# Where each head's coefficient of the second softmax is computed: on POOL for blocks 1 to 3, or on DVE for all blocks

## The chip, the cores and the metric

The kernel runs on the 8 cores of one Trainium2 chip. Each core takes one of the 8 sequences (512 tokens of 128 features) and the cores do not talk to each other. The metric is the device time of the slowest core in microseconds; lower is better. Engines are named as in the profile: PE (TensorE), DVE (VectorE), ACT (ScalarE), POOL (GpSimd), SP (SyncE, here a DMA queue).

## The reference

A transformer layer with differential attention and a mixture of experts. What matters here is the attention: each of 16 heads has two causal softmaxes over the same queries, and the second one is subtracted with a weight per head.

```python
attn_exp = jax.nn.softmax(s1, axis=-1)
attn_noise = jax.nn.softmax(s2, axis=-1)
lam = jax.nn.sigmoid(lambda_logit)[None, :, None, None]
attn = attn_exp - lam * attn_noise
denom = jnp.maximum(jnp.sum(jnp.abs(attn), axis=-1, keepdims=True), 1e-06)
attn = attn / denom
out = jnp.einsum('bhqk,bhkd->bhqd', attn, v)
...
x = x + _layernorm(_L0_attn_ref(_layernorm(x, axis=-1), ...), axis=-1)
x = x + _layernorm(_L0_ffn_ref(_layernorm(x, axis=-1), ...), axis=-1)
```

The FFN that follows routes each token to 2 of 8 experts and adds a shared expert; the kernel computes all experts and weighs them.

## The kernel before

**Blocks, heads and ticks.** A core's 512 queries are four blocks of 128 (block 0 to 3). Because of the causal mask, block j has 128·(j+1) keys. A head of a block is one unit of work, 64 in all, numbered u = 16·block + head. The program is written as a software pipeline in ticks t: at tick t every engine does its step for head u = t − lag, so the order on each engine is fixed by hand, with semaphores between engines. In one tick PE makes scores (L919, mask added at L922) for head t and transposes of head t − 5 (L1008), ACT makes the exponentials of head t (L529, whose accumulated sums go to `Z`), DVE makes the row maxima `nm` one fill ahead (L686), and the value product follows at t − 7 (L1032).

**The coefficient.** The kernel forms ex1·1 + ex2·negc instead of two normalised softmaxes: `negc` = −lam·Z1/Z2 for each query row, a 128x1 column, and the final division by the sum of absolute values takes out the common factor. It takes a reciprocal of Z2 into `rz` and one multiplication into `negc`; both have four slots. For block 0, DVE does it for two heads at once (L817, L818, L840). For blocks 1 to 3 POOL does it (L472, a power of −1, and L473), head by head, at tick u + 2 (`LAG_C`), as soon as ACT has made the head's exponentials (`s_free`).

**The combination.** The combination `ex` (called x in semaphores) is written over the first exponential. DVE does it in one instruction (L807) at tick u + 3. In blocks 2 and 3 every odd head but the last (15 heads: 33, 35, ... 61) is done by POOL in two instructions at tick u + 2, right behind its coefficient: `scaled` (L481) and `ex` (L483). PE transposes it at tick u + 5.

**What else is in POOL's queue.** POOL is also the engine of every 1/sqrt(variance + eps) of the layer norms (`inv_std`: L445 `ve`, L446 `rstd`, for the kinds att, x1 and out), and of the accumulation of the expert outputs into `yacc` (L501, L502). Per tick its order is: `inv_std` steps, the coefficient, the combination if the head is POOL's, then `yacc`. DVE waits for these: `aon` and `n2` (L614) for `rstd_att` and `rstd_x`, the statistics `bst_out` (L607) for `yacc`, and the final normalisation of `yacc` (L614) for `rstd_out`.

**DVE's tick.** Row maxima for the next fills, `act` (L794, the gate of one FFN item), the combination of head t − 3, `gact` (L827), and between them `short_steps(p)` for p = 0 to 4, single steps of the norms and of the routing (L655 to L676), which a table places. The FFN items of a block are spread over the ticks of the next blocks.

## Time and profile before

| what | us |
|---|---|
| time before, three runs | 242.91, 243.76, 244.52 (median 243.76) |
| profiled execution: span of the slowest core | 247.2 |
| profiled execution: spans of the 8 cores | 243.2 to 247.2 |
| busy PE, DVE, ACT, POOL | 186.8, 164.2, 132.5, 103.5 |
| last load of `k_stack` lands, attention of block 1 goes on | about 84 |
| last combination of head 63 ends, no attention scores left | about 195 |

The profiled execution has no time of its own beside its span; the span of its slowest core is 3.4 us above the median of the timed runs. The program has three parts: up to about 84 us the chain of waits runs through the DMAs that lay out q and k, from 84 to 195 us the four engines work side by side on attention and the FFN of earlier blocks, and after 195 us the FFN of the last block is left, mostly on PE. A row of the timeline gives a start and a duration; on DVE the durations of neighbours overlap by some 0.08 us, so what an operation costs its queue is the distance from its start to the next one's.

### The profile page before, as it was taken

To read this page: it belongs to the slowest core of one execution; us is meant where nothing else is said; L and a number is where in the kernel's file an instruction comes from. 1 tells how busy PE (TensorE), PEld (TensorE's weight loads), DVE (VectorE), ACT (ScalarE), POOL (GpSimd) and SP (SyncE) were. 2 spreads that over 40 slices of the span, in tenths; PEclk is the share of its full clock that TensorE was granted. 3 is DMA by queue.
4 is the path that set the end of the run, shared out by engine and by line. 5 is a ranking of instruction groups with operands and counts; after the bars stand their busy time and mean duration, and the time that the engine had idled before them with its cause. 6 is when DMAs were issued, how large, how long until landed. Compare 5 with 4: busy or idle time off the path is not lost.

```text
span 247.2 us, 5446 instructions; the slowest of 8 cores (243.2 to 247.2 us)
## 1 busy us (share of the span) xinstructions
PE 186.8 (76%) x1403; PEld 143.4 (58%) x1404; DVE 164.2 (66%) x450; ACT 132.5 (54%) x440; POOL 103.5 (42%) x203
## 2 busy tenths in 40 slices
PE   5499980344264459879898997989989589999991
PEld 1235440212142237558676785867878379999981
DVE  2634892252535178998789799888899607758662
ACT  0412881182526155766999997799898313231110
POOL 3700500050502047656658888884886301222101
PEclk9999995555555575999999999999999778888887
DMA  3960521111173400000000000000000000000000
GB/s 97 270 229 0 149 79 76 78 79 76 79 185 102 119 4 0 0 4 0 5 0 4 1 3 0 15 3 0 3 3 1 3 11 0 3 3 0 3 11 12
DMA packets 8106, 10.55 MB, mean 43 GB/s; under 512 B 620, under 2 KB 7084, under 8 KB 8076
## 3 DMA queue, kind: packets, MB, share of 16 engines
q1 hardware_dynamic: 7788, 9.87, 12.9%
q10 hardware_dynamic: 288, 0.34, 0.4%
q8 instruction: 12, 0.20, 0.3%
q14 instruction: 18, 0.15, 0.2%
HBM read 8.76 MB, written 1.44 MB: 41 GB/s over the span
## 4 chain that ended last, share of the span: by engine, by line
PE 33%; issue 14%; SPq 14%; DMA 11%; DVE 11%; POOL 10%; ACT 3%; POOLq 1%; DVEq 1%; ACTq 0%
DMA k_stack<-qk_parts 9%; PE H L988 8%; SPq L381 7%; PE S L988 5%; SPq L387 4%; PE OB L1032 3%; PE OB L1054 3%; POOL rz L472 3%; DVE nm L686 2%; PE S L919 2%; SPq L374 2%; PE S L1054 2%; DMA xin<-x 2%; PE XB L1008 2%; PE S L913 2%
## 5 line engine op out<-in xcount | busy, mean ns | idle before, releaser
L686 DVE TENSOR_REDUCE nm<-S 128x1 f32<-128x384 f32 (+3 forms) x88 | 54.6, 634 | 39.4 <-PE S L922 39.1
L529 ACT ACTIVATE ex<-S,nm 128x128 f32<-128x128 f32 (+3 forms) x128 | 67.1, 544 | 20.0 <-DVE nm L686 20.0
L919 PE MATMUL S<-k_stack,q_stack 72*128 72x256 bf16 (+2 forms) x96 | 32.3, 374 | 39.6 <-DMA k_stack<-qk_parts 31.3
L472 POOL TENSOR_TENSOR rz<-Z,minus_one 128x1 f32<-128x1 f32 x48 | 27.5, 572 | 42.9 <-ACT ex L529 42.6
L919 PEld LDWEIGHTS S<-k_stack,q_stack 72*128 72x128 bf16 x96 | 9.9, 109 | 51.3 <-issue 50.0
L560 ACT COPY xT<-XB 128x512 f32<-128x512 f32 (+2 forms) x45 | 23.7, 526 | 25.8 <-PE XB L1008 25.6
L988 PE MATMUL H<-n2T,w1s 128*128 128x128 f32 x160 | 27.4, 297 | 3.1 <-DVE gact L827 2.7
L529 ACT ACTIVATION_READ_ACCUMULATOR ex<-S,nm 128x1 f32 x128 | 28.2, 220 | 0.0
L1008 PE MATMUL XB<-ident,ex 128*128 128x128 f32 x148 | 26.8, 300 | 1.5 <-DVE ex L807 1.2
L807 DVE SCALAR_TENSOR_TENSOR ex<-ex,negc 128x128 f32<-128x128 f32 (+3 forms) x49 | 26.2, 547 | 1.0 <-POOL negc L473 0.4
L545 ACT ACTIVATE th<-H 128x256 f32<-128x256 f32 x40 | 15.8, 394 | 20.0 <-PE H L988 20.0
L988 PEld LDWEIGHTS H<-n2T,w1s 128*128 128x128 f32 x160 | 22.3, 202 | 6.6 <-issue 4.7
L988 PE MATMUL H<-n2T,w3s 128*128 128x128 f32 x160 | 25.7, 286 | 0.0
L922 PE MATMUL S<-maskb,identb 128*128 128x128 bf16 (+2 forms) x87 | 24.0, 276 | 0.0
L988 PEld LDWEIGHTS H<-n2T,w3s 128*128 128x128 f32 x160 | 22.4, 203 | 0.0
L473 POOL TENSOR_SCALAR negc<-Z,rz,nlam 128x1 f32<-128x1 f32 x48 | 18.6, 387 | 8.8 <-POOL rz L472 8.8
L1008 PEld LDWEIGHTS XB<-ident,ex 128*128 128x128 f32 x148 | 20.0, 158 | 3.8 <-issue 2.8
L794 DVE SCALAR_TENSOR_TENSOR act<-th,H 128x256 f32<-128x256 f32 x40 | 16.3, 411 | 4.1 <-ACT th L545 3.9
L483 POOL TENSOR_TENSOR ex<-scaled,ex 128x384 f32<-128x384 f32 (+1 forms) x15 | 17.6, 1172 | 2.2
L570 ACT ACTIVATE ex<-ex 128x384 f32<-128x384 f32 (+1 forms) x30 | 18.3, 609 | 0.0
L827 DVE TENSOR_TENSOR gact<-act,H 128x256 f32<-128x256 f32 x40 | 16.2, 414 | 1.5 <-DVE act L794 0.7
L1032 PE MATMUL OB<-xT,vpad 128*32 128x128 f32 x320 | 17.0, 316 | 0.0
(153 smaller groups left out, 312.7 us busy)
## 6 DMA issues: line engine op xcount, KB each, us to landing
k_stack<-qk_parts SPq DMA_DIRECT2D x8, 288.0 KB
w1s<-w SPq DMA_DIRECT2D x1, 1408.0 KB, 9.2
w3s<-w SPq DMA_DIRECT2D x1, 1408.0 KB, 12.4
qk_parts<-parts SPq DMA_DIRECT2D x9, 128.0 KB, 2.6
q_stack<-qk_parts SPq DMA_DIRECT2D x12, 96.0 KB
w2s<-w_full SPq DMA_DIRECT2D x1, 1024.0 KB, 17.9
w2s<-w_rest SPq DMA_DIRECT2D x1, 384.0 KB, 15.3
wp<-wproj ACTq DMA_DIRECT2D x1, 324.0 KB, 3.8
```

What stands on the lines that cost most here:

```text
L472: then_wait(gp.tensor_tensor(rz[:, i:i + 1], Z[:, zb, 1, h:h + 1], minus_one[:, :], ALU.pow))
L473: gp.tensor_scalar(negc[:, i:i + 1], Z[:, zb, 0, h:h + 1], rz[:, i:i + 1], nlam[:, h:h + 1], ALU.mult, ALU.mult).then_inc(negc_ready, 1)
L529: ins = nc.scalar.activation(ex[:, u % EXR, m, 0:N], S[f % RING][:, c * N:(c + 1) * N], ACT.Exp, bias=nm[:, u % NMR, m:m + 1], scale=1.0, ...
L560: nc.scalar.copy(xT[:, grp % 2, u % G:u % G + w, 0:N], xt_banks[xt_bank[unit_of[u]]][:, 0:w * N].rearrange("p (w n) -> p w n", n=N)).then_ ...
L570: nc.scalar.activation(X, X, ACT.Abs, accum_out=sab[:, (u // H) % 2, u % H:u % H + 1]).then_inc(abs_ready, 1)
L686: v.tensor_reduce(dst, src, AX.X, ALU.max, negate=True).then_inc(nm_ready, 1)
L807: v.scalar_tensor_tensor(out=ex[:, buf, 0, 0:N], in0=ex[:, buf, 1, 0:N], scalar=negc[:, u % 4:u % 4 + 1], in1=ex[:, buf, 0, 0:N], op0=ALU. ...
L919: mm(sbank[:, c * N:(c + 1) * N], stacks[0][:, h, j * P:(j + 1) * P], stacks[1 + m][:, h, 0:N], start=(c == 0), stop=False, skip_group_che ...
L922: mm(diagonal, identb[:, :], maskb[:, 0:w, :], start=False, stop=True, skip_group_check=True).then_inc(s_full, 1)
L988: last = mm(hb[:, col:col + P], ws[:, ITEM * i + c, :], n2T[:, b, :], start=True, stop=True)
L1008: last = tr(xt_banks[xt_bank[k]][:, col:col + P], ex[:, u % EXR, 0, c * P:(c + 1) * P], ident[:, :])
L1032: last = mm(OB[QUAD * i:QUAD * (i + 1), g * P:(g + 1) * P], vpad[:, c, G * g + i, :], xT[:, grp % 2, i, c * P:(c + 1) * P], start=(c == 0) ...
```

## The change

POOL no longer computes coefficients. `minus_one` and the two instructions L472 and L473 go (48 of each). DVE computes them for every block: for block 0 still in pairs, now with the reciprocal first; for blocks 1 to 3 one head per tick, with a `reciprocal` after the combination of head t − 3 and a `tensor_scalar` with two column scalars behind `gact`, near the end of tick u + 2. That is 96 instructions more on DVE and 96 fewer on POOL. For the 15 heads whose combination is POOL's, `scaled` now waits for DVE's `negc`, and DVE's `tensor_scalar` waits, where its slot was used by a POOL head four heads earlier, for that combination.

```diff
--- before.py
+++ after.py
@@ -131,8 +131,6 @@
 
     ABS_2, ABS_3 = (1, 1, 1, 1), (1, 1, 1, 1)
     POOL_2, POOL_3 = (0, 1, 0, 1), (0, 1, 0, 1)
-
-    COEF_FROM = 16
 
     NO_DOWN_FIRST = (0, 1, 2, 3, 4, 5, 7, 8, 9, 10)
     NO_DOWN = [NO_DOWN_FIRST] * (NJ - 2) + [(0, 1, 2, 3, 4, 6, 7, 8)] * 2
@@ -250,7 +248,7 @@
         ident, identb = sb("ident", [P, P]), sb("identb", [P, P], BF16)
         maskf, maskb = sb("maskf", [P, P]), sb("maskb", [P, 4, P], BF16)
         headsel, qscale = sb("headsel", [P, G, NG]), sb("qscale", [P, G])
-        minus_half, minus_one = sb("minus_half", [P, 1]), sb("minus_one", [P, 1])
+        minus_half = sb("minus_half", [P, 1])
         zeros = sb("zeros", [P, 512], BF16)
         wp = sb("wp", [P, 5 * D + E])
         lam_in, nlam = sb("lam_in", [P, H]), sb("nlam", [P, H])
@@ -426,7 +424,6 @@
 
 
             gp.memset(minus_half[:, :], -0.5)
-            gp.memset(minus_one[:, :], -1.0)
             gp.memset(ident[:, :], 0.0)
             gp.memset(maskf[:, :], 0.0)
             then_wait(gp.memset(headsel[:, :, :], SCALE))
@@ -465,19 +462,12 @@
                     inv_std("out", b)
 
                 u = t - LAG_C
-                h, zb, i, N, buf = u % H, (u // H) % 2, u % 4, span(u), u % EXR
-                if COEF_FROM <= u < HEADS:
-                    pool.wait_ge(*x_ready(u - 4))
-                    pool.wait_ge(s_free, fill_of[u, 1] + 1)
-                    then_wait(gp.tensor_tensor(rz[:, i:i + 1], Z[:, zb, 1, h:h + 1], minus_one[:, :], ALU.pow))
-                    gp.tensor_scalar(negc[:, i:i + 1], Z[:, zb, 0, h:h + 1], rz[:, i:i + 1], nlam[:, h:h + 1],
-                                     ALU.mult, ALU.mult).then_inc(negc_ready, 1)
-
+                i, N, buf = u % 4, span(u), u % EXR
                 if 0 <= u < HEADS and x_on_pool[u]:
                     used = x_ready(u)[1] - 1
                     if used:
                         pool.wait_ge(x_pool, used)
-                    pool.wait_ge(negc_ready, u - COEF_FROM + 1)
+                    pool.wait_ge(negc_ready, x_ready(u)[1])
                     then_wait(gp.tensor_scalar(scaled[:, 0:N], ex[:, buf, 1, 0:N], negc[:, i:i + 1], 1.0,
                                                ALU.mult, ALU.mult))
                     gp.tensor_tensor(ex[:, buf, 0, 0:N], scaled[:, 0:N], ex[:, buf, 0, 0:N],
@@ -686,7 +676,7 @@
                 v.tensor_reduce(dst, src, AX.X, ALU.max, negate=True).then_inc(nm_ready, 1)
 
             mark = {}
-            sab_mark = rz_mark = negc_mark = 0
+            sab_mark, negc_marks = 0, {}
             proj_bank = (YB, OB, HB[1])
             row_max(0)
             for t in range(TICKS):
@@ -800,22 +790,20 @@
                     if u >= HEADS or x_on_pool[u]:
                         continue
                     N, buf = span(u), u % EXR
-                    if u < COEF_FROM:
-                        after(negc_mark)
-                    else:
-                        dve.wait_ge(negc_ready, u - COEF_FROM + 1)
+                    after(negc_marks[u])
                     v.scalar_tensor_tensor(out=ex[:, buf, 0, 0:N], in0=ex[:, buf, 1, 0:N],
                                            scalar=negc[:, u % 4:u % 4 + 1], in1=ex[:, buf, 0, 0:N],
                                            op0=ALU.mult, op1=ALU.add).then_inc(x_dve, 1)
 
-                taken = [u for u in heads_at(t, LAG_C) if u < COEF_FROM]
+                taken = heads_at(t, LAG_C) if t - LAG_C < H else [u for u in [t - LAG_C] if u < HEADS]
                 if taken:
-                    u, i = taken[0], taken[0] % 4
+                    cu, cw, ci, zb, h = taken[0], len(taken), taken[0] % 4, taken[0] // H % 2, taken[0] % H
                     dve.wait_ge(s_free, fill_of[taken[-1], 1] + 1)
-                    if u == 0:
+                    if cu == 0:
                         after(nlam_mark)
-                    note(v.tensor_tensor(negc[:, i:i + 2], Z[:, 0, 0, u:u + 2], nlam[:, u:u + 2], ALU.mult))
-                    rz_mark = note(v.reciprocal(rz[:, i:i + 2], Z[:, 0, 1, u:u + 2]))
+                    coef_mark = note(v.reciprocal(rz[:, ci:ci + cw], Z[:, zb, 1, h:h + cw]))
+                    if cw == 2:
+                        coef_mark = note(v.tensor_tensor(negc[:, ci:ci + cw], Z[:, zb, 0, h:h + cw], nlam[:, h:h + cw], ALU.mult))
                 short_steps(3)
 
                 for bi in gated:
@@ -836,8 +824,19 @@
                                                     ex[:, u % EXR:u % EXR + w, 0, 0:span(u)],
                                                     AX.X, ALU.add, apply_absolute_value=True))
                 if taken:
-                    after(rz_mark)
-                    negc_mark = note(v.tensor_tensor(negc[:, i:i + 2], negc[:, i:i + 2], rz[:, i:i + 2], ALU.mult))
+                    after(coef_mark)
+                    for n in taken:
+                        if n >= 4 and x_on_pool[n - 4]:
+                            dve.wait_ge(*x_ready(n - 4))
+                    if cw == 2:
+                        ins = v.tensor_tensor(negc[:, ci:ci + cw], negc[:, ci:ci + cw], rz[:, ci:ci + cw], ALU.mult)
+                    else:
+                        ins = v.tensor_scalar(negc[:, ci:ci + 1], Z[:, zb, 0, h:h + 1], rz[:, ci:ci + 1],
+                                              nlam[:, h:h + 1], ALU.mult, ALU.mult)
+                    if x_on_pool[cu]:
+                        ins.then_inc(negc_ready, 1)
+                    else:
+                        negc_marks[cu] = negc_marks[taken[-1]] = note(ins)
 
                 for b, d in downs_at.get(t - 1, ()):
                     dve.wait_ge(*down_made(b, d))
```

What it does to POOL's queue, around heads 49 and 51 (first heads of block 3). Before; the first row belongs to head 49:

```order
L472 TENSOR_TENSOR rz<-Z,minus_one 128x1 [waits x_pool,s_free]
L473 TENSOR_SCALAR negc<-Z,rz,nlam 128x1 [waits pool_order]
L481 TENSOR_SCALAR scaled<-ex,negc 128x512 [waits x_pool,negc_ready]
L483 TENSOR_TENSOR ex<-scaled,ex 128x512 [waits pool_order]
L501 TENSOR_TENSOR yacc<-yacc,yexp 128x128 [waits y_used,y_added]
L501 TENSOR_TENSOR yacc<-yacc,yexp 128x128 [waits pool_order]
L502 TENSOR_TENSOR yacc<-yacc,yexp 128x128 [waits pool_order]
L472 TENSOR_TENSOR rz<-Z,minus_one 128x1 [waits x_dve,s_free]
L473 TENSOR_SCALAR negc<-Z,rz,nlam 128x1 [waits pool_order]
L472 TENSOR_TENSOR rz<-Z,minus_one 128x1 [waits x_pool,s_free]
L473 TENSOR_SCALAR negc<-Z,rz,nlam 128x1 [waits pool_order]
L481 TENSOR_SCALAR scaled<-ex,negc 128x512 [waits x_pool,negc_ready]
```

and now, from head 49's combination on:

```order
L471 TENSOR_SCALAR scaled<-ex,negc 128x512 [waits x_pool,negc_ready]
L473 TENSOR_TENSOR ex<-scaled,ex 128x512 [waits pool_order]
L491 TENSOR_TENSOR yacc<-yacc,yexp 128x128 [waits y_used,y_added]
L491 TENSOR_TENSOR yacc<-yacc,yexp 128x128 [waits pool_order]
L492 TENSOR_TENSOR yacc<-yacc,yexp 128x128 [waits pool_order]
L471 TENSOR_SCALAR scaled<-ex,negc 128x512 [waits x_pool,negc_ready]
L473 TENSOR_TENSOR ex<-scaled,ex 128x512 [waits pool_order]
L442 TENSOR_SCALAR ve_out<-mv_out 128x1 [waits st_out]
L443 TENSOR_TENSOR rstd_out<-ve_out,minus_half 128x1 [waits pool_order]
```

The two instructions of each coefficient are gone, and `scaled` waits for `negc_ready`, which now comes from DVE. The rest has its old order: `yacc` behind head 49's `ex`, `ve_out` and `rstd_out` behind head 51's `ex`.

On DVE, from the end of the tick in which head 49's coefficient is made (t = 51). Before:

```order
L827 TENSOR_TENSOR gact<-act,H 128x256 [waits dve_order,y_full]
L686 TENSOR_REDUCE nm<-S 128x1 [waits s_full]
L607 BN_STATS bst_out<-yacc 128x6 [waits y_added]
L686 TENSOR_REDUCE nm<-S 128x1 [waits s_full]
L794 SCALAR_TENSOR_TENSOR act<-th,H 128x256 [waits th_ready]
L611 BN_AGGR mv_out<-bst_out 128x2 [waits dve_order]
```

and now:

```order
L815 TENSOR_TENSOR gact<-act,H 128x256 [waits dve_order,y_full]
L834 TENSOR_SCALAR negc<-Z,rz,nlam 128x1 [waits dve_order,x_pool]
L676 TENSOR_REDUCE nm<-S 128x1 [waits s_full]
L597 BN_STATS bst_out<-yacc 128x6 [waits y_added]
L676 TENSOR_REDUCE nm<-S 128x1 [waits s_full]
L784 SCALAR_TENSOR_TENSOR act<-th,H 128x256 [waits th_ready]
L804 RECIPROCAL rz<-Z 128x1 [waits s_free]
```

The `negc` of head 49 stands one row maximum ahead of `bst_out`, which waits for the `yacc` that POOL does behind head 49's combination.

Two ticks later, at the place of head 51's coefficient (t = 53), DVE's queue before:

```order
L686 TENSOR_REDUCE nm<-S 128x1 [waits s_full] x2
L794 SCALAR_TENSOR_TENSOR act<-th,H 128x256 [waits th_ready]
L807 SCALAR_TENSOR_TENSOR ex<-ex,negc 128x512 [waits negc_ready]
L827 TENSOR_TENSOR gact<-act,H 128x256 [waits dve_order,y_full]
L614 TENSOR_SCALAR yacc<-yacc,mv_out,rstd_out 128x128 [waits rs_out]
```

and now:

```order
L676 TENSOR_REDUCE nm<-S 128x1 [waits s_full] x2
L784 SCALAR_TENSOR_TENSOR act<-th,H 128x256 [waits th_ready]
L794 SCALAR_TENSOR_TENSOR ex<-ex,negc 128x512 [waits dve_order]
L804 RECIPROCAL rz<-Z 128x1 [waits s_free]
L815 TENSOR_TENSOR gact<-act,H 128x256 [waits dve_order,y_full]
L834 TENSOR_SCALAR negc<-Z,rz,nlam 128x1 [waits dve_order,x_pool]
L604 TENSOR_SCALAR yacc<-yacc,mv_out,rstd_out 128x128 [waits rs_out]
```

The `negc` of head 51 stands directly ahead of the normalisation of `yacc`, which waits for `rs_out`, that is for `rstd_out`, which POOL does behind head 51's combination.

## Rows read from the trace of the kernel before

**Rows 1.** Windows view, slowest core, four stretches: busy us (instructions) per engine.

```profile
core 2: us, PE busy (x) PEld busy (x) DVE busy (x) ACT busy (x) POOL busy (x), PEclk, DMA share, GB/s
84.00:111.00 27.00, 21.37 (x161) 15.67 (x162) 22.01 (x61) 15.51 (x52) 14.79 (x30) 0.79 0.03 9
111.00:128.70 17.70, 16.71 (x162) 13.63 (x161) 14.43 (x38) 15.51 (x53) 10.88 (x18) 1.00 0.01 2
128.70:157.10 28.40, 25.32 (x229) 19.78 (x228) 25.79 (x65) 25.88 (x83) 23.52 (x43) 1.00 0.01 2
157.10:195.00 37.90, 32.43 (x345) 26.76 (x343) 32.94 (x82) 32.47 (x93) 27.41 (x46) 0.99 0.01 4
```

**Rows 2.** Chain of waits between 128.7 and 157.1 us, shares by engine and line.

```profile
by line: issue 36.6%; POOL rz L472 21.2%; POOL scaled L481 11.2%; POOL yacc L501 8.0%; POOL negc L473 7.0%; POOL ex L483 6.6%; POOL rstd_out L446 2.0%; POOL ve_out L445 1.8%; DVE gact L827 1.5%; POOLq L425 1.3%; POOL ve_att L445 0.7%; POOL 
```

**Rows 3.** Groups by form, POOL, 84 to 195 us: busy us, mean ns | idle before.

```profile
L472 POOL TENSOR_TENSOR rz<-Z,minus_one 128x1 f32<-128x1 f32 x38 | 22.0, 578 | 6.2 <-ACT ex L529 6.2
L473 POOL TENSOR_SCALAR negc<-Z,rz,nlam 128x1 f32<-128x1 f32 x38 | 15.0, 394 | 7.0 <-POOL rz L472 7.0
```

**Rows 4.** Timeline, POOL: start us, us, instruction [idle before <-releaser].

```profile
132.18 0.58 POOL L481 TENSOR_SCALAR scaled<-ex,negc 128x384 f32<-128x384 f32 x1 [0.17 <-POOL negc L473]
132.91 1.12 POOL L483 TENSOR_TENSOR ex<-scaled,ex 128x384 f32<-128x384 f32 x1
134.12 0.19 POOL L445 TENSOR_SCALAR ve_x<-mv_x 128x1 f32<-128x1 f32 x1
134.46 0.55 POOL L446 TENSOR_TENSOR rstd_x<-ve_x,minus_half 128x1 f32<-128x1 f32 x1
...
147.23 0.69 POOL L481 TENSOR_SCALAR scaled<-ex,negc 128x512 f32<-128x512 f32 x1 [0.17 <-POOL negc L473]
148.07 1.27 POOL L483 TENSOR_TENSOR ex<-scaled,ex 128x512 f32<-128x512 f32 x1
149.30 1.46 POOL L501 TENSOR_TENSOR yacc<-yacc,yexp 128x128 f32<-128x128 f32 x2
150.90 0.46 POOL L502 TENSOR_TENSOR yacc<-yacc,yexp 128x128 f32<-128x128 f32 x1
```

**Rows 5.** Timeline, DVE, small operations.

```profile
104.29 0.25 DVE L661 TENSOR_SCALAR gtv<-sc,m 128x8 f32<-128x8 f32 x1
104.45 0.22 DVE L662 TENSOR_SCALAR cin<-sc,m 128x8 f32<-128x8 f32 x1
...
143.56 0.15 DVE L655 RECIPROCAL se<-se 128x1 f32<-128x1 f32 x1
143.63 0.67 DVE L686 TENSOR_REDUCE nm<-S 128x1 f32<-128x512 f32 x1
```

**Rows 6.** Timeline, DVE, 147 to 158 us.

```profile
148.46 0.90 DVE L671 SCALAR_TENSOR_TENSOR cum<-cum,eqv 128x8 f32<-128x8 f32 x1
...
151.03 0.68 DVE L686 TENSOR_REDUCE nm<-S 128x1 f32<-128x512 f32 x1
151.63 0.28 DVE L607 BATCH_NORM_STATS2 bst_out<-yacc 128x6 f32<-128x128 f32 x1
...
154.86 1.38 DVE L807 SCALAR_TENSOR_TENSOR ex<-ex,negc 128x512 f32<-128x512 f32 x1
...
157.10 0.35 DVE L614 TENSOR_SCALAR yacc<-yacc,mv_out,rstd_out 128x128 f32<-128x128 f32 x1 [0.53 <-POOL rstd_out L446]
```

**Rows 7.** Timeline, DVE, the three normalisations before the FFN.

```profile
128.34 0.41 DVE L827 TENSOR_TENSOR gact<-act,H 128x256 f32<-128x256 f32 x1
...
130.13 0.41 DVE L614 TENSOR_SCALAR aon<-YB,mv_att,rstd_att 128x128 f32<-128x128 f32 x1
...
133.18 0.38 DVE L827 TENSOR_TENSOR gact<-act,H 128x256 f32<-128x256 f32 x1
...
135.20 0.34 DVE L614 TENSOR_SCALAR n<-x,mv_x,rstd_x 128x128 f32<-128x128 f32 x1
...
177.54 0.35 DVE L614 TENSOR_SCALAR n<-x,mv_x,rstd_x 128x128 f32<-128x128 f32 x1 [0.69 <-POOL rstd_x L446]
```


## The prediction

> **What bounds the kernel now.** I read the windows view first, to see which engine has slack in which stretch. Only 84 to 195 us can change much, since before it DMAs set the pace and after it no coefficient is left. There DVE is busy 22.0 of 27.0 us, 14.4 of 17.7, 25.8 of 28.4 and 32.9 of 37.9 [rows 1]: 15.8 us free in all, 2.6 of them between 128.7 and 157.1, where ACT (25.9) and PE (25.3) are as full. The chain of waits of that stretch says something else at first sight: almost every share is POOL's, with rz and negc alone 28% and much of the 36.6% of "issue" standing between POOL's instructions [rows 2]. The reader is to see that a chain names one path that leaves no gap, not how far the next path is behind. The timeline of DVE tells that: at the end of the chain, at 157.10, DVE had waited for POOL 0.53 us and no more [rows 6]. So POOL and DVE run level here, and what counts is DVE's queue, which is in order: its work plus its waits.
>
> **The change part by part.**
>
> *POOL loses work.* Of 48 coefficients, 38 (heads 26 to 63) fall behind 84 us; they cost POOL 22.0 + 15.0 us of busy time and 7.0 us between the two instructions [rows 3], 44 us or some 1.1 us a head. Nothing of this is a gain by itself: it is worth what others waited for POOL. In the hot stretch that is the 0.53 us above, and DVE operations that were held while POOL ran.
>
> *DVE gets work.* A reciprocal of one column takes its queue 0.07 us (143.56 to 143.63); a `tensor_scalar` with a column scalar takes 0.16 us (104.29 to 104.45), measured at 8 elements, for one element I take 0.14 [rows 5]. That is 0.21 us a head. The wait for the reciprocal costs nothing where `gact` stands between, which is so in most ticks. Bounds for a head: 0.14, if the reciprocal falls into the gap between `act` and `gact`, and 0.37, the two full durations (0.15 and 0.22) with nothing overlapped. By stretches: 16 heads in 84 to 128.7, 3.4 us beside 8.3 us of free DVE time, of which I take 0.6 as lengthening; 10 heads in 128.7 to 157.1, 2.1 us; 12 heads behind, of which the last two stand in front of a wait for `yacc` that is there anyway, 2.1 us.
>
> *DVE operations that POOL held.* L671, a 128x8 operation on two SBUF inputs, started at 148.46 and took 0.90 us; it ended at 149.36, just as POOL's `ex` (148.07 for 1.27 us) ended [rows 4, 6]. L807 took 1.38 us at 154.86 [rows 6], against some 0.74 for its like. Now POOL's combination starts at the end of DVE's odd ticks and runs through the even ones, which have no L807 in blocks 2 and 3, and head 49's no longer lies beside L671. I take back 1.4 us in the hot stretch (0.75 and 0.65).
>
> *A new wait, and what is queued behind it.* This is the main term. Before, POOL made its coefficient as soon as ACT's sums were there and ran its combination at once, often ahead of DVE. Now `scaled` can't start before DVE has reached its `negc`, at the end of tick u + 2. Everything behind `scaled` in POOL's queue waits too, and at five places that is something which DVE itself needs within a few instructions. The price of the POOL piece, counted from the start of DVE's `negc`: 0.22 us for it [rows 5] and 0.17 for the hand-over (what `scaled` waits behind POOL's own negc [rows 4], taken for DVE's too), so 0.4. Then from `scaled` to the next instruction 1.94 us at 384 columns and 2.07 at 512; then either `ve` and `rstd`, 0.34 + 0.55, or three additions of `yacc`, 2.06 as measured with some hold in it (149.30 to 151.36), I take 1.7 to 2.0 [rows 4]; and 0.1 back to DVE. So 3.3 us for a norm behind 384 columns, 3.45 behind 512, 4.3 for `yacc` behind 512. Against that stands what DVE does meanwhile:
>
> 1. `aon` of block 1, behind head 41: from the end of `gact` (0.33 behind 128.34) to 130.13 DVE had 1.45 us of work [rows 7], with the new instructions 1.66: stands 1.6 us.
> 2. `n2` of block 1, behind head 43: 133.18 to 135.20 less `gact`, 1.7 us [rows 7], with `negc` 1.84: stands 1.4 us.
> 3. `bst_out` of block 0, behind head 49: one row maximum (151.03 to 151.63, 0.60 [rows 6]) and `negc`, 0.74: stands 3.5 us. Before it did not wait at all.
> 4. `yacc` of block 0, behind head 51: nothing but `negc` lies between, 0.14: stands 3.3 us, in place of 0.53 [rows 6], so 2.8 more.
> 5. `n2` of block 2, behind head 57: two row maxima of 0.60 and `negc`, 1.34: stands 2.1 us in place of 0.69 [rows 7], 1.4 more.
>
> Behind each of them wait DVE's next row maxima, for these ACT's exponentials, for these PE's score banks, and DVE's own `gact` and with it PE's next FFN items: all four engines. Bounds of this term: 10.7 us if each wait counts in full, and nothing if POOL somehow ran ahead. DVE's free time in the hot stretch is the least that can close: 2.6 less 0.53, 2.1 us, which I take as closed completely.
>
> *What stays.* PE's transposes take head u at tick u + 5. POOL's combination now ends some 2.5 us behind the end of tick u + 2, about one tick, so two are left. The slot waits of the new `tensor_scalar` (head n − 4) are for combinations two ticks old. The order of ACT, PE and SP is as before.
>
> *The sum.* 84 to 128.7: +0.6. 128.7 to 157.1: 1.6 + 1.4 + 3.5 + 2.8 = 9.3, plus 2.1, less 1.4, less 2.1, is +7.9. 157.1 to 195: 1.4 + 2.1 less 1.1 of the 5.0 us free there, +2.4. Together +10.9. While DVE stands for over 3 us twice, ACT and PE finish all they have, and waits that DVE had for them just behind may go too; I take 0.9 off for it: +10.0. For the profiled execution that is 247.2 to 257.2 us of span; it lay 3.4 us over the median of the timed runs, and the stretches are alike in both, so the forecast is 243.8 + 10 = 253.8 us. The likeliest case's own range is 250 to 257.5: a quarter to a third of the stalls hidden on one side, 0.37 us a head and nothing hidden on the other.
>
> **The rivals.**
>
> *Faster: POOL's relief counts.* For it speaks the chain of waits, POOL from 128.9 to 157.0. If POOL's coefficients were what held this stretch and its queue got ahead, the stretch would shrink to DVE's work: 25.8 less 1.4 plus 2.1, 26.5 us in place of 28.4, and 0.7 us of the wait at 177.54 would go: −2.6, or 241.2 us. It decides if the combination, though it starts later, is off POOL's queue before the norms are asked for. Against it stands the order: at places 3 and 4 one instruction or none lies between DVE's `negc` and the wait.
>
> *No change: the stalls are absorbed.* DVE's new waits fall where ACT or PE set the pace, and DVE catches up in its free time. For it: ACT is as busy as DVE from 128.7 to 157.1. Against it: DVE has 2.1 us free there, and the waits add 9.3. Time by it: free time of all stretches takes the added work and all but 1 us of the stalls, 244.8.
>
> *Slower still: the new `tensor_scalar` is itself held.* It reads three SBUF columns, and L671 shows an operation of 8 columns held 0.75 us by POOL [rows 6]. If each of the 38 waits for what POOL runs, some 0.15 us on average (a fifth of that hold), 5.7 us are added: 259.5. Against it: at the end of an even tick POOL's combination has mostly ended, 2.5 us behind a tick of about 2.6.
>
> By the Trainium skill, "SBUF — State Buffer", section "Who interferes with whom", a `tensor_scalar` from SBUF to SBUF can enter a mode that takes the port pair shared with GpSimd, and whoever comes second is blocked for the whole instruction; a DVE operation with two SBUF inputs is blocked by a GpSimd operation that reads SBUF. The held L671 agrees with the second half; for the first half at one column no row here speaks. By that rule the last rival is possible, and the reciprocal, with one input, would never be held.
>
> **How the numbers follow.** Likeliest 0.74 (253.8), held `tensor_scalar` 0.12 (259.5), absorbed 0.08 (244.8), faster 0.06 (241.2). The range 247 to 258 leaves out faster and absorbed and most of the held case, about 2 in 10. Within 1% is 241.3 to 246.2, about what a measurement of this kernel can tell from no change: 0.07 with nearly all of the absorbed case. Slower by over 1%: 0.87. Faster by over 1%: 0.06.
>
> **What would show it.** In the profile after: L472 and L473 gone from POOL; DVE with 96 more short instructions, 8 to 14 us of busy time over all; DVE's waits for POOL's `yacc` and `rstd` in the view of waits with five new places, 3.5 and 3.3 us the longest (`bst_out` and `yacc` of block 0), and POOL's `scaled` waiting for DVE's `negc`. The stretch from 128.7 us to the first output block's normalisation would be some 36 us long instead of 28.4. I am wrong if DVE waits less than 5 us for POOL in all, or if it does wait 10 us and the time is within 1%. If `negc` on DVE lasts over 0.4 us on average, the last rival is at work.

## The result and the profile after

| | us, median (lowest to highest) |
|---|---|
| before, four runs on the same chip | 243.99 (242.91 to 244.52) |
| after, four runs | 258.31 (258.22 to 263.74) |
| after / before | 1.0589, 95% interval 1.0557 to 1.0622 |
| profiled execution of after: its time, span of the slowest core | 258.38, 256.8 |

The change makes the kernel 5.9% slower, 14.3 us. Forecast were 10.0 us (253.8, range 247 to 258), so the sign was right and the time lies just outside the range. The kernel before takes 243.9 to 249.3 us on the chips used below, so the runs are told as ratios to before on their own chip. In some executions the cores of one die show a lower clock and the time is longer (the 263.74 here); the ratios leave these out, and of the profiles below only that of "the ten other heads later" is of such an execution.

The page's first line for the slowest core (busy us, share of the span, instructions):

```profile
PE 189.0 (74%) x1404; PEld 144.9 (56%) x1404; DVE 172.6 (67%) x546; ACT 133.6 (52%) x440; POOL 57.0 (22%) x106
```

POOL fell from 103.5 us to 57.0, DVE rose from 164.2 to 172.6: the work moved as announced. The slowdown is not in these sums. DVE's timeline has it, at exactly the five places of the prediction:

```profile
133.34 0.41 DVE L604 TENSOR_SCALAR aon<-YB,mv_att,rstd_att 128x128 f32<-128x128 f32 x1 [1.59 <-POOL rstd_att L443]
...
140.07 0.40 DVE L604 TENSOR_SCALAR n<-x,mv_x,rstd_x 128x128 f32<-128x128 f32 x1 [1.59 <-POOL rstd_x L443]
...
150.38 0.76 DVE L647 TENSOR_SCALAR sc<-sc,se 128x8 f32<-128x8 f32 x1
...
156.06 0.27 DVE L834 TENSOR_SCALAR negc<-Z,rz,nlam 128x1 f32<-128x1 f32 x1
156.24 0.68 DVE L676 TENSOR_REDUCE nm<-S 128x1 f32<-128x512 f32 x1
160.31 0.29 DVE L597 BATCH_NORM_STATS2 bst_out<-yacc 128x6 f32<-128x128 f32 x1 [3.38 <-POOL yacc L492]
...
164.79 0.27 DVE L834 TENSOR_SCALAR negc<-Z,rz,nlam 128x1 f32<-128x1 f32 x1
168.78 0.35 DVE L604 TENSOR_SCALAR yacc<-yacc,mv_out,rstd_out 128x128 f32<-128x128 f32 x1 [3.71 <-POOL rstd_out L443]
...
192.00 0.34 DVE L604 TENSOR_SCALAR n<-x,mv_x,rstd_x 128x128 f32<-128x128 f32 x1 [2.17 <-POOL rstd_x L443]
```

Each bracket behind a releaser is time in which DVE stood for POOL: 1.59, 1.59, 3.38, 3.71 and 2.17 us, where the rows of before had nothing, nothing, nothing, 0.53 and 0.69 [rows 6, 7]. That is 11.2 us more. The row to see is the pair 164.79 and 168.78: between the `negc` of head 51 and the normalisation that waits there is no other work of DVE. POOL's timeline shows what it did in the two long waits:

```profile
150.11 1.00 POOL L473 TENSOR_TENSOR ex<-scaled,ex 128x384 f32<-128x384 f32 x1
156.50 0.69 POOL L471 TENSOR_SCALAR scaled<-ex,negc 128x512 f32<-128x512 f32 x1 [5.39 <-DVE negc L834]
157.34 1.26 POOL L473 TENSOR_TENSOR ex<-scaled,ex 128x512 f32<-128x512 f32 x1
158.56 1.05 POOL L491 TENSOR_TENSOR yacc<-yacc,yexp 128x128 f32<-128x128 f32 x2
159.75 0.45 POOL L492 TENSOR_TENSOR yacc<-yacc,yexp 128x128 f32<-128x128 f32 x1
165.24 0.69 POOL L471 TENSOR_SCALAR scaled<-ex,negc 128x512 f32<-128x512 f32 x1 [5.03 <-DVE negc L834]
166.07 1.27 POOL L473 TENSOR_TENSOR ex<-scaled,ex 128x512 f32<-128x512 f32 x1
...
167.77 0.55 POOL L443 TENSOR_TENSOR rstd_out<-ve_out,minus_half 128x1 f32<-128x1 f32 x1
```

`scaled` starts 0.44 us behind the start of DVE's `negc` (156.06, 164.79), then `ex`, and only then what DVE waits for. As `negc` itself lasts 0.27 us, the hand-over is 0.17 us, as long as behind POOL's own `negc` [rows 4]. The hand-over from DVE is thus not the loss; the loss is the place of `negc` in DVE's queue.

DVE's groups from 84 to 212 us (count, busy us, mean ns, idle before):

```profile
L834 DVE TENSOR_SCALAR negc<-Z,rz,nlam 128x1 f32<-128x1 f32 x39 | 10.5, 269 | 0.8 <-DVE rz L804 0.4
L794 DVE SCALAR_TENSOR_TENSOR ex<-ex,negc 128x512 f32<-128x512 f32 x9 | 6.7, 740 | 0.0
L804 DVE RECIPROCAL rz<-Z 128x1 f32<-128x1 f32 x39 | 6.1, 156 | 0.0
```

The new `negc` lasts 0.27 us and takes its queue 0.18 (156.06 to 156.24), where the prediction took 0.14. L794, the L807 of before, lasts 0.74 on average; the instruction of 1.38 us [rows 6] is gone.

What was not foreseen is in PE's columns. Windows of the slowest core (columns as in [rows 1]; the third figure from the right is the granted clock, as a share of full speed):

```profile
core 6: us, PE busy (x) PEld busy (x) DVE busy (x) ACT busy (x) POOL busy (x), PEclk, DMA share, GB/s
155.00:160.00 5.00, 2.87 (x20) 1.73 (x18) 1.93 (x7) 2.34 (x8) 3.07 (x5) 1.00 0.00 0
160.00:165.00 5.00, 2.79 (x13) 2.54 (x14) 4.67 (x14) 3.46 (x11) 0.21 (x1) 0.58 0.00 0
165.00:170.00 5.00, 5.00 (x21) 4.16 (x20) 1.18 (x4) 1.40 (x4) 2.70 (x4) 0.50 0.00 2
```

From 160 to 170 us the clock is near 0.5, the lower of its two levels, where in the kernel before it had been 1.00 or 0.99 between 128.7 and 195 us [rows 1]. From 165 to 170 us PE is busy all the time, at half speed, while DVE stands. The clock also falls from 140 to 150 us, behind places 1 and 2 (0.88 and 0.78 in the same view). PE's timeline shows what came before:

```profile
156.81 0.61 PE L987 MATMUL H<-n2T,w3s 128*128 128x128 f32 x4
...
162.21 0.59 PE L918 MATMUL S<-k_stack,q_stack 72*128 72x512 bf16 x1 [3.83 <-ACT ex L519]
...
163.65 1.06 PE L987 MATMUL H<-n2T,w3s 128*128 128x128 f32 x4
...
165.89 4.32 PE L1053 MATMUL YB<-w2s,gact 128*128 128x128 f32 x16
...
171.30 0.61 PE L987 MATMUL H<-n2T,w3s 128*128 128x128 f32 x4
```

PE had stood 3.83 us for ACT, which had no row maximum from the waiting DVE. Behind that, four FFN matmuls take 1.06 us in place of 0.61, and the 16 matmuls of L1053 take 4.32. By 171.30 they take 0.61 again.

To compare runs I use the distance on DVE from the start of the combination of head 32 (the first with 384 columns) to that of head 63 (the last with 512). It holds all five places and neither the start nor the end of the program. The source view of the combination's line has both in one row, as the first and the last start. Before, core 2:

```profile
L807 DVE SCALAR_TENSOR_TENSOR ex<-ex,negc x17: 525/720/1380, 106.8 to 194.1; 128x512 f32<-128x512 f32 x9, 128x384 f32<-128x384 f32 x8
```

After, core 6:

```profile
L794 DVE SCALAR_TENSOR_TENSOR ex<-ex,negc x17: 525/719/746, 107.9 to 210.0; 128x512 f32<-128x512 f32 x9, 128x384 f32<-128x384 f32 x8
```

87.3 and 102.1 us. Over the eight cores the median is 87.1 before (87.0 to 87.9) and 102.1 after (100.4 to 102.5): 15.0 us, so all of the slowdown lies here.

### The profile page after: what moved, and what is told of

It reads as the page before. It is cut to its first block, busy times and chain, and to the rows that moved or that the text cites. A ratio compares the mean times of both kernels' runs of the same rounds, so it can differ in the third digit from the quotient of the medians.

```text
span 256.8 us, 5412 instructions; the slowest of 8 cores (252.9 to 256.8 us)
## 1 busy us (share of the span) xinstructions
PE 189.0 (74%) x1404; PEld 144.9 (56%) x1404; DVE 172.6 (67%) x546; ACT 133.6 (52%) x440; POOL 57.0 (22%) x106
## 4 chain that ended last, share of the span: by engine, by line
PE 41%; SPq 13%; issue 12%; DMA 11%; DVE 10%; POOL 6%; ACT 4%; DVEq 1%; POOLq 0%; ACTq 0%
PE H L987 11%; DMA k_stack<-qk_parts 9%; SPq L379 7%; PE S L918 4%; PE S L987 4%; SPq L385 4%; PE OB L1031 4%; PE YB L1053 3%; PE XB L1007 3%; PE OB L1053 3%; SPq L372 2%; ACT ex L519 2%; DVE nm L676 2%; DMA xin<-x 2%; PE S L1053 2%
## 5 line engine op out<-in xcount | busy, mean ns | idle before, releaser
L918 PE MATMUL S<-k_stack,q_stack 72*128 72x256 bf16 (+2 forms) x96 | 33.5, 388 | 44.9 <-DMA k_stack<-qk_parts 31.6
L987 PE MATMUL H<-n2T,w1s 128*128 128x128 f32 x160 | 28.8, 307 | 1.3 <-DVE gact L815 0.9
L1007 PE MATMUL XB<-ident,ex 128*128 128x128 f32 x148 | 28.5, 315 | 0.4 <-ACT xT L550 0.3
L987 PE MATMUL H<-n2T,w3s 128*128 128x128 f32 x160 | 26.6, 293 | 0.0
L987 PEld LDWEIGHTS H<-n2T,w1s 128*128 128x128 f32 x160 | 23.5, 211 | 5.3 <-issue 3.7
L471 POOL TENSOR_SCALAR scaled<-ex,negc 128x384 f32<-128x384 f32 (+1 forms) x15 | 9.5, 635 | 71.9 <-DVE negc L834 71.9
L794 DVE SCALAR_TENSOR_TENSOR ex<-ex,negc 128x128 f32<-128x128 f32 (+3 forms) x49 | 23.9, 501 | 0.6
L987 PEld LDWEIGHTS H<-n2T,w3s 128*128 128x128 f32 x160 | 23.3, 210 | 0.0
L1007 PEld LDWEIGHTS XB<-ident,ex 128*128 128x128 f32 x148 | 21.5, 167 | 2.7 <-issue 1.6
L473 POOL TENSOR_TENSOR ex<-scaled,ex 128x384 f32<-128x384 f32 (+1 forms) x15 | 16.9, 1124 | 2.2
L784 DVE SCALAR_TENSOR_TENSOR act<-th,H 128x256 f32<-128x256 f32 x40 | 16.3, 412 | 1.4 <-ACT th L535 1.4
L1053 PE MATMUL YB<-w2s,gact 128*128 128x128 f32 (+2 forms) x104 | 15.6, 305 | 1.5 <-DVE aon L604 1.5
## 6 DMA issues: line engine op xcount, KB each, us to landing
w3s<-w SPq DMA_DIRECT2D x1, 1408.0 KB, 12.5
```

Source lines behind the costliest of these rows:

```text
L794: v.scalar_tensor_tensor(out=ex[:, buf, 0, 0:N], in0=ex[:, buf, 1, 0:N], scalar=negc[:, u % 4:u % 4 + 1], in1=ex[:, buf, 0, 0:N], op0=ALU. ...
L918: mm(sbank[:, c * N:(c + 1) * N], stacks[0][:, h, j * P:(j + 1) * P], stacks[1 + m][:, h, 0:N], start=(c == 0), stop=False, skip_group_che ...
L987: last = mm(hb[:, col:col + P], ws[:, ITEM * i + c, :], n2T[:, b, :], start=True, stop=True)
L1007: last = tr(xt_banks[xt_bank[k]][:, col:col + P], ex[:, u % EXR, 0, c * P:(c + 1) * P], ident[:, :])
L1053: last = mm(products[:, i * D:(i + 1) * D], gact[0:rows, ch, :], w2s[0:rows, ch, :], start=(c == 0), stop=(c == len(groups[e]) - 1))
```

## The experiments

Two theories stood after the result. By the first (order) the time goes into DVE's five waits, because POOL's combination now hangs on a late place in DVE's queue and POOL's norms and `yacc` stand behind it. By the second (work) it goes into DVE's 96 more instructions. A third (clock) came up with the windows above. "Distance" is that from head 32 to head 63, median of eight cores. The kernel before has a distance from the first chip alone (87.1), so differences of distance between runs of different chips are good to about 1.5 us, which is how far the changed kernel itself differs (100.6 to 102.1).

| run | ratio to before (95%) | distance, us |
|---|---|---|
| the change again, two chips | 1.0479 (1.0409 to 1.0548), 1.0543 (1.0502 to 1.0584) | 100.6, 100.9 |
| all POOL combinations a tick later | 1.0053 (1.0025 to 1.0080) | 89.2 |
| before, with DVE's added work only | 1.0125 (1.0059 to 1.0190) | 89.3 |
| before, with the added wait only | 1.0382 (1.0341 to 1.0423) | 98.0 |
| heads 49, 51 later | 1.0229 (1.0177 to 1.0280) | 94.5 |
| heads 41, 43, 57 later | 1.0274 (1.0197 to 1.0351) | 97.0 |
| the ten other heads later | 1.0485 (1.0424 to 1.0546) | 101.0 |
| coefficient early in the tick | 1.0271 (1.0226 to 1.0315) | 92.5 |
| PE kept busy, two chips | 1.0490 (1.0455 to 1.0526), 1.0472 (1.0438 to 1.0505) | 99.9, 99.8 |
| before, same matmuls of zeros | 1.0294 (1.0243 to 1.0344) | 94.1 |
| split coefficients, two chips | 0.9947 (0.9922 to 0.9972), 0.9921 (0.9889 to 0.9954) | 85.7, 85.7 |

**All POOL combinations one tick later.** The edit to after, in POOL's block:

```diff
-                u = t - LAG_C
+                u = t - LAG_X
```

> The changed kernel, but POOL runs its combination of head u one tick later in its queue (t - 3 in place of t - 2), so that the norm steps and the additions of yacc that stood behind the combinations of heads 41, 43, 49, 51 and 57 now stand ahead of them; the work of every engine is the same. Order theory (DVE stands at five places because POOL's queue is held by a combination that waits for DVE's negc): the five waits, 12.4 us in the trace of the changed kernel, go, the time is 246 to 249 us, that is 2 to 5 us over the kernel before. Work theory (96 more instructions on DVE are what costs): no change, 258 us. Held theory (DVE's tensor_scalar blocked by POOL): 255 to 260 us, since the collisions only move.

All of DVE's added work stays, and the order alone changes: `scaled` now stands where DVE's `negc` is a tick old, and the norms and `yacc` of that tick go first. The distance is 89.2 us, 11.4 to 12.9 less than in the changed kernel on its three chips. The time is 0.5% over before, where the order theory expected 2 to 5 us over it. DVE's waits for POOL between 84 and 200 us (total, times, longest), core 3:

```profile
DVE bst_out L597 <- POOL yacc L492: 1.1, 1, 1.1
...
```

The 3.38, 3.71, 1.59 and 2.17 of the five places are gone from the view. So the work theory falls as the main cause.

**DVE's added work alone.** Before, with an unused reciprocal and `tensor_scalar` per head at the places of after (into `rz2`, `negc2`), POOL as before:

```diff
+                    extra_mark = note(v.reciprocal(rz2[:, ci:ci + 1], Z[:, zb, 1, hh:hh + 1]))
...
+                    note(v.tensor_scalar(negc2[:, ci:ci + 1], Z[:, zb, 0, hh:hh + 1], rz2[:, ci:ci + 1],
+                                         nlam[:, hh:hh + 1], ALU.mult, ALU.mult))
```

> The kernel before, with POOL doing all it did, and DVE in addition making a reciprocal and a tensor_scalar per head of blocks 1 to 3 at the places of the changed kernel, into columns that nobody reads (work added, result unused). Order theory: it shows the price of DVE's work alone, 38 heads behind 84 us by 0.21 us less what its free time takes, +3 to +6 us. Work theory: +12 us or more. Held theory: negc-like instructions of over 0.35 us on average and +7 us or more.

2.2 us more distance for 31 heads at 0.25 us, 7.8 us of queue: most of the work went into free time. On the two cores that kept the clock at 1.00 nearly all through it is 1.1 us (88.2 and 88.3). The time is 1.25% longer, 3.1 us, at the low end of the 3 to 6 that were expected. This run also settles the rival of the held `tensor_scalar`. Two rows of core 2, and the group (84 to 200 us):

```profile
141.40 0.99 POOL L484 TENSOR_TENSOR ex<-scaled,ex 128x384 f32<-128x384 f32 x1
...
141.41 0.27 DVE L846 TENSOR_SCALAR negc<-Z,rz,nlam 128x1 f32<-128x1 f32 x1
```

```profile
L846 DVE TENSOR_SCALAR negc<-Z,rz,nlam 128x1 f32<-128x1 f32 x39 | 10.4, 266 | 0.7
```

The `negc` at 141.41 starts while POOL's `ex` runs and takes the usual 0.27 us. So do 24 to 26 of the 39 on each core: they start inside an instruction of POOL, and none takes over 0.28. On this core six of them start inside its `ex`; most of the others start inside POOL's own one-column work.

**The added wait alone.** Before, POOL still computing every coefficient, but its combination waits for a memset of one column that DVE does at the old end of tick u + 2:

```diff
                     pool.wait_ge(negc_ready, u - COEF_FROM + 1)
+                    pool.wait_ge(reached, x_ready(u)[1])
...
+                if 0 <= t - LAG_C < HEADS and x_on_pool[t - LAG_C]:
+                    v.memset(token[:, :], 0.0).then_inc(reached, 1)
```

> The kernel before, with POOL's coefficients and all its work, but the combination of each of POOL's 15 heads also waits for a signal that DVE gives with one tiny memset at the place where the changed kernel has its negc. Order theory: the five waits come back, +9 to +13 us, 253 to 257 us, the more so as POOL's queue also holds the coefficients of the next heads behind the wait. Work theory: 15 memsets of some 0.07 us, at most +1 us.

10.9 us of distance with none of the coefficients moved, and 3.8% of time (9 to 13 us were expected; it is 9.5). DVE's waits for POOL on core 3 from 84 to 200 us, first in the kernel before, then in this run:

```profile
DVE bst_out L607 <- POOL yacc L502: 1.6, 1, 1.6
DVE n L614 <- POOL rstd_x L446: 0.7, 1, 0.7
DVE yacc L614 <- POOL rstd_out L446: 0.5, 1, 0.5
DVE ex L807 <- POOL negc L473: 0.3, 1, 0.3
DVE aon L614 <- POOL rstd_att L446: 0.2, 1, 0.2
```

```profile
DVE bst_out L610 <- POOL yacc L505: 5.3, 2, 3.4
DVE n L617 <- POOL rstd_x L448: 3.8, 2, 2.2
DVE yacc L617 <- POOL rstd_out L448: 3.4, 1, 3.4
DVE aon L617 <- POOL rstd_att L448: 2.5, 3, 1.6
DVE ex L810 <- POOL negc L475: 1.3, 2, 1.0
```

The same places as in after, by nearly the same amounts (3.4, 2.2, 3.4, 1.6 the longest), and some smaller ones: 16.3 us in all against 3.3, so 13.0 us of added waits for 10.9 us of distance. In these 10.9 us there is also a loss of clock, behind place 3 and again behind place 5:

```profile
150.00:155.00 5.00, 3.22 (x17) 2.79 (x17) 4.13 (x11) 3.81 (x12) 2.07 (x5) 0.73 0.00 2
...
180.00:185.00 5.00, 2.43 (x12) 2.15 (x13) 4.56 (x12) 2.00 (x6) 1.80 (x5) 0.81 0.00 0
```

Every core of this run lost 3.4 us of full clock within the distance (the length of each stretch times one minus its clock, summed); before, six cores lost none and two 1.7. This run and the last give 10.9 + 2.2 = 13.1 us, against 13.4 to 15.0 for the change itself, whose cores lost 5.1 to 10.3.

**Which places.** The change once more, and three kernels that move single combinations one tick later in POOL's queue (`LATE` differs):

```diff
-                u = t - LAG_C
-                i, N, buf = u % 4, span(u), u % EXR
-                if 0 <= u < HEADS and x_on_pool[u]:
+                LATE = (49, 51)
+                for u in [t - LAG_X, t - LAG_C]:
+                    if not (0 <= u < HEADS and x_on_pool[u] and (u in LATE) == (u == t - LAG_X)):
+                        continue
+                    i, N, buf = u % 4, span(u), u % EXR
```

> The changed kernel once more, so that the three next to it are read against it on one chip. All theories: a ratio of 1.04 to 1.06 to the kernel before. DVE's waits for POOL at the five places 1.6, 1.6, 3.4, 3.7 and 2.2 us.

> The changed kernel, but POOL's combinations of heads 49 and 51 stand one tick later in POOL's queue, behind yacc and behind rstd_out (places 3 and 4). Order theory: the two waits of 3.4 and 3.7 us go, the rest stays, 6 to 7 us less than the changed kernel if what a wait costs is its own length; 8 to 11 us less if DVE's waits for PE's scores just behind each (1.2 and 0.8 us) come from it too, which is my theory of why the free time did not close. Rival, that many waits all over the queue cost the time and not these places: under 3 us less.

> The changed kernel, but the combinations of heads 41, 43 and 57 one tick later in POOL's queue, behind the rstd that DVE asks for (places 1, 2 and 5, waits of 1.6, 1.6 and 2.2 us). Order theory: 4 to 6 us less than the changed kernel. Rival, that the short waits fall into free time and only the two long ones count: under 2 us less.

> The changed kernel, but the combinations of the ten other POOL heads (33, 35, 37, 39, 45, 47, 53, 55, 59, 61) one tick later in POOL's queue. Nothing that DVE asks for soon stands behind them. Order theory: within 1.5 us of the changed kernel. Rival, that the late combinations cost by coming late to PE's transposes or by running beside DVE's work: 3 us or more away from it, in either direction.

DVE's waits for POOL with 49 and 51 late, and then with 41, 43 and 57 late (core 2, 84 to 200 us):

```profile
DVE n L606 <- POOL rstd_x L443: 3.8, 2, 2.2
...
DVE aon L606 <- POOL rstd_att L443: 2.0, 2, 1.6
```

```profile
DVE bst_out L599 <- POOL yacc L494: 4.5, 2, 3.4
DVE yacc L606 <- POOL rstd_out L443: 3.7, 1, 3.7
...
```

Each edit takes its own places out of the list and leaves the others. With 49 and 51 late, 6.1 us of distance and 6.6 us of time (261.93 to 255.29) go for 7.1 us of waits; with the other three late, 3.6 us of distance and 5.8 of time for 5.4 us of waits; together 9.7 of distance for 12.5 of waits. The ten combinations that have no waiter behind them change nothing (0.2 us of time). So it is the five places, the two groups each worth most of their own length, and not the lateness of POOL's combinations. My upper theory for 49 and 51, 8 to 11 us, was too high.

**The coefficient early in the tick.** The same instructions on DVE, ahead of `act`:

```diff
+                    single_mark = note(v.reciprocal(rz[:, ci:ci + 1], Z[:, zb, 1, h:h + 1]))
                 for f in fills_at[t][1:] if t < HEADS else ():
                     row_max(f)
                 short_steps(0)
+                if single is not None:
+                    after(single_mark)
+                    slot_free(n)
+                    ins = v.tensor_scalar(negc[:, ci:ci + 1], Z[:, zb, 0, h:h + 1], rz[:, ci:ci + 1],
+                                          nlam[:, h:h + 1], ALU.mult, ALU.mult)
```

> The changed kernel, but in blocks 1 to 3 DVE makes the coefficient at the head of its tick: the reciprocal first, the tensor_scalar behind the first row maximum, ahead of act, the combination and gact. The same 96 instructions, each some 1.9 us earlier in DVE's queue. Order theory: POOL's combination starts that much earlier, so the five waits of 1.6, 1.6, 3.4, 3.7 and 2.2 us shrink to about 0, 0, 1.5, 1.8 and 0.3, and the kernel comes out 7 to 11 us under the changed one. Rival, that the reciprocal waits for ACT's sums at the head of the tick and DVE stands there instead: within 3 us of the changed kernel or slower.

The ratio is 1.0271 where the changed kernel had 1.0479 to 1.0589, on other chips: 5 to 8 us less, where 7 to 11 were expected. Expected were waits of 0, 0, 1.5, 1.8 and 0.3; measured on core 2:

```profile
DVE yacc L604 <- POOL rstd_out L443: 2.2, 1, 2.2
DVE bst_out L597 <- POOL yacc L492: 1.0, 1, 1.0
```

The two short norms and the fifth place are gone, the two long waits are 1.0 and 2.2. So the length of a wait follows from where the last needed instruction stands in DVE's queue.

**PE kept busy.** After, with 28 matmuls of zeros where PE ran dry, and the same in before. The edit also puts the second scores of these four ticks ahead of the transposes:

```diff
+                    filler = {44: 5, 46: 3, 52: 12, 53: 8}.get(t, 0)
+                    if filler:
+                        for f in todo[1:]:
+                            scores(f)
+                        for _ in range(filler):
+                            mm(XB[:, :], zeros[:, 0:P], zeros[:, :], start=True, stop=True)
```

> The changed kernel with 28 more matmuls of zeros (128x512, into the bank that the transposes then overwrite) in PE's queue: 5, 3, 12 and 8 of them in ticks 44, 46, 52 and 53, where PE ran dry because DVE waited for POOL; the second scores of these ticks stand ahead of them. DVE's waits for POOL stay as they are. Clock theory: the granted clock of the changed kernel falls to 0.5 behind the waits of places 1 and 2 and again behind places 3 and 4, and about half of that loss reaches the time (per core, each us of full clock lost adds some 0.5 us between the combinations of heads 32 and 63). With PE kept busy the clock stays at 1.00 there and that distance comes out 3 to 4 us shorter than in the changed kernel, though work was added. Rival, that the clock is a by-product and the stalls alone cost the time: the distance is the same or longer by up to 1 us.

> The kernel before with the same 28 matmuls of zeros in the same ticks. There the granted clock was 1.00 all through these ticks, so nothing can be gained by it. Both theories: as long as before or longer, by up to 6 us, since these ticks have little room on PE; it is the price of the added matmuls alone, to be held against the run with them in the changed kernel.

> The changed kernel a third time, beside the one whose PE is kept busy, on one chip. Both theories: a ratio of 1.045 to 1.062 to the kernel before, the granted clock at 0.5 for some microseconds behind the waits of places 1 and 2 or 3 and 4, and 100 to 102.5 us between the combinations of heads 32 and 63.

> The changed kernel with the same 28 matmuls of zeros in ticks 44, 46, 52 and 53. Clock theory: 1.5 to 3 us less than the changed kernel beside it in the time, and the distance from head 32 to head 63 shorter on each core by about half of the full clock that this core lost in the changed kernel. Rival: the difference of the earlier pair was one of chips; beside each other the two agree within 1 us.

Windows and PE's timeline of the second such run, core 6:

```profile
160.00:165.00 5.00, 4.56 (x31) 3.13 (x30) 2.19 (x7) 3.11 (x10) 2.25 (x4) 1.00 0.02 3
165.00:170.00 5.00, 4.33 (x54) 3.41 (x53) 3.97 (x12) 2.16 (x7) 0.44 (x1) 1.00 0.05 15
```

```profile
155.34 2.75 PE L1009 MATMUL XB<-zeros 128*128 128x512 bf16 x12
...
163.60 2.34 PE L1059 MATMUL YB<-w2s,gact 128*128 128x128 f32 x16
```

The clock is 1.00 where it was 0.58 and 0.50, L1059 (the L1053 of after) takes 2.34 us for the same 16 matmuls in place of 4.32, and DVE's five waits are 1.6, 1.6, 3.4, 3.7 and 2.2 as before the edit. Beside the changed kernel on one chip the time is 2.0 us less (257.63 to 255.65) and the distance 1.2 us less, although PE has 6.7 us more to do; in the kernel before the same matmuls cost 7.0 us of distance. So the low clock costs time, as far as the gain is not due to the new place of the four second scores, which no run tries alone. The 1.5 to 3 us of time that were expected came. The distance fell by less than expected in both runs: in the first by 0.7 to 2.2 us against the changed kernel on other chips, in place of 3 to 4, and in the second by 1.2, where half of the lost clock (6.8 us in the median core) would be 3.4. How much would come without the price of the filler is not measured.

The cores of the changed kernel say something on it. Over its three profiles, cores that lost 5.1 or 5.2 us of full clock in the distance needed 99.7 to 100.0 us, those that lost 6.8 needed 100.4 to 101.5, those with 7.6 to 8.5 100.4 to 102.1, and those with 10.2 or 10.3 102.4 or 102.5. Their waits for POOL are the same. That is some 0.5 us per us lost, 2.5 to 5 us in all; it is an estimate from these cores. Two cores of the second profile are left out of it: their clock stood at 0.81 for most of the distance, they lost 18 us and needed only 101.4 and 102.1.

**The split.** POOL keeps the coefficients of its own 15 heads (L472 and L473 of before under the condition `x_on_pool[u]`), DVE does the other 33, and its wait for a slot that a POOL head used stands ahead of the reciprocal. The line that chooses DVE's heads:

```diff
-                taken = heads_at(t, LAG_C) if t - LAG_C < H else [u for u in [t - LAG_C] if u < HEADS]
+                taken = heads_at(t, LAG_C) if t - LAG_C < H else [u for u in [t - LAG_C] if u < HEADS and not x_on_pool[u]]
```

> The coefficients of the 15 heads whose combination is POOL's are computed on POOL again, as before; the other 33 of blocks 1 to 3 on DVE. No instruction of POOL waits for DVE's negc any more, DVE has 66 more instructions than before in place of 96. Order theory: the waits go, 243 to 247 us, and below 244 if POOL's relief is worth anything. Work theory: two thirds of the loss stays, about 253.5 us.

> The split of the coefficients (those of the 15 POOL heads on POOL, the rest on DVE) on another chip. Order theory: no wait at the five places, so the same ratio as on the first chip, 0.992 to 0.998 to the kernel before, and 85.3 to 86.1 us between the combinations of heads 32 and 63 in place of 87.1. Rival: the gain of 0.5% was one of that chip, and here the ratio is 1.000 or above.

Faster than the kernel before on both chips, by 0.5% and 0.8%: small, but both intervals lie below 1. The distance is 1.4 us less than before. DVE's rows of places 3 and 4, core 3:

```profile
151.41 0.28 DVE L604 BATCH_NORM_STATS2 bst_out<-yacc 128x6 f32<-128x128 f32 x1
...
155.82 0.34 DVE L611 TENSOR_SCALAR yacc<-yacc,mv_out,rstd_out 128x128 f32<-128x128 f32 x1
```

Neither waits. POOL is relieved of 33 coefficients, no chain through DVE stands ahead of its combinations, and the wait for POOL of 0.53 us that before had [rows 6] is gone; that at `n` of block 2 is still 0.69 us on most cores. This is in the direction of the rival "POOL's relief counts"; its 2.6 us came to 1.4 of distance and 1.8 to 2.0 of time, once the order was kept. That the relief is what gains them is argued, not tried by itself.

## Why the prediction was right, and where it was wrong

**The five places: right, and of the right size.** Predicted 1.6, 1.4, 3.5, 2.8 and 1.4 us more, 10.7 in all; the profile has 1.59, 1.59, 3.38, 3.18 and 1.48, 11.2 in all. The price of POOL's piece from the start of `negc` was put at 4.3 us for `yacc`; it was 4.25 (156.06 to 160.31). The runs with single heads late show that both groups of places cost by their own. That the time is mostly the wait and not the work is shown by the runs with one of the two alone.

**PE's clock: the step that failed.** The sum has no term for it. The windows view of before showed 1.00 or 0.99 from 111 us on [rows 1], and I took PE's durations as fixed, without a reason why they should stay so when PE is made to stand. PE idled 3.83 us and then ran at half clock for up to 10 us. By the Trainium skill, "TensorE: Matmul & The Clock Gate", section "Part 1: The HAM clock gate", the engine's clock is halved when it has been idle and restored when it has been busy; the trace agrees, with 0.58 and 0.50 behind the idle time and 1.00 in the run where that time was filled. Some 2.0 us of the 14.3 came back in that run, the price of the filler already paid. The estimate from the cores puts the whole term at 2.5 to 5 us; with it taken off, the 13.4 to 15.0 us of distance are some 10 to 11, near the forecast of 10.0. That is beyond the losses seen in these cores, so it is no more than an estimate. The stretch from where DVE reaches `aon` of block 1 to the first normalisation of `yacc` points the same way. Forecast were 7.9 us more. The median of the cores is 26.9 us before, 27.0 with the work alone, 34.0 with the wait alone (1.7 us of full clock lost), and 35.8 to 37.2 in the three profiles of the changed kernel (3.6 to 5.7 lost). How large the term is exactly stays open.

**Free time: right in the sum by luck, wrong in what it takes.** The sum charged 4.8 us for DVE's work and took 4.1 off again (2.1 in the hot stretch, 1.1 behind it, 0.9 over all), in part because free time would swallow some of the waits. The runs show it the other way round: of 7.8 us of added queue 1.1 to 2.2 reached the distance, of 13.0 us of added wait 10.9 (wait alone, with some loss of clock in it). So the work was charged 2.6 to 3.7 us too high and too much was taken off the waits, and the two errors nearly cancel: 0.7 us net in the forecast, 1.1 for the work at full clock in the run. Without the deductions the sum would have been 14.1 us, close to the 14.3 measured, but by luck too, since it would hold the dear work and no clock. A wait of 3.4 us stops row maxima, then ACT, then PE, and all of them start again together; a short instruction in a tick with a gap stops nobody. That last sentence is read from the rows (PE's idle 3.83 behind DVE's 3.38), not tried by itself.

**The other terms.** 0.21 us a head was close (0.25 measured). The 1.4 us given back for operations that POOL held were right (L671 0.90 is now 0.16, L807 1.38 is 0.74). With the measured terms the distance is 11.2 for the waits, 1.1 for work, less 1.4 for held operations, and 2.5 to 5 for the clock (the estimate above): 13.4 to 15.9, against 13.4 to 15.0 measured. How it divides more finely is open.

**The rivals.** Faster: only with the order mended (the split). Absorbed: false, as above. Held `tensor_scalar`: false, though its 259.5 us lay nearer to the measured time than the forecast did; `negc` took 0.269 us on average, and at most 0.28 beside a running POOL. By the Trainium skill, "SBUF — State Buffer", section "Who interferes with whom", a `tensor_scalar` from SBUF to SBUF can, if its operands meet certain conditions, be blocked by POOL. The trace agrees for 8 columns: `sc` at 150.38 took 0.76 us and ended at 151.14, as POOL's `ex` (150.11 for 1.00 us) ended. For one column no hold is seen: 24 to 26 coefficients on each core started inside a POOL instruction, and none was held.

## What to carry to other kernels

A small operation that is moved to another in-order engine takes its whole place in that queue with it: ask what waits on its result, what stands behind that waiter, and who needs it, and count the instructions between the two on the engine that closes the circle. Charge such a wait with most of its length (here 10.9 us for 13.0), also where engines show free time; free time hid most of the added work, and little of a stop of the engine that feeds the others. Then ask how long PE will stand in it, and add what its lower clock costs behind. If work has to be divided between two engines, divide by who uses the result, as the split does.

## What the runs showed of the hardware

- PE's clock fell to 0.5 behind an idle time of 3.83 us in a stretch where it had been 1.00 throughout, and with it the same four matmuls went from 0.61 to 1.06 us; sixteen took 4.32 where they took 2.34 with the clock kept up. A wait on DVE so becomes slow work on PE.
- 28 matmuls of zeros (6.7 us busy), with the second scores of their ticks moved ahead, made the changed kernel 2.0 us faster, and cost the kernel before 7.0 us of distance.
- A DVE `tensor_scalar` of one column that started inside a POOL instruction took 0.26 to 0.28 us in all cases (24 to 26 a core, five to seven of them inside POOL's `ex`), while a `tensor_scalar` of 8 columns (`sc`) beside POOL's `ex` took 0.76, and L671 with two SBUF inputs of 8 columns 0.90 [rows 6].
